# Fusing the routing of an eight-expert block into the retention stage of a two-layer kernel

## What was changed

The routing of the eight-expert block leaves its own stage and runs inside the retention stage, some groups behind it: a group's rows are normalised one step after VectorE adds the retention's result, and scattered three steps after it, by GpSimd, between the two halves of the retention's own sums. The router class, so far used by the four-expert stage, now handles the top two and their weights; its other methods (`collect`, `guess`, `settle`, `score`, `take_scores`, `place`) move with it and compute what they did. VectorE takes over the two rests of the split products (`take_rest`) from GpSimd; ScalarE takes the normalisation of the routed rows. The four projections share three PSUM banks instead of four, so that one bank is free for the gate's scores and the ranks. The rank product stands behind the first projection and the transposition, the gate's product ahead of the mixing product. SyncE waits for the tables and writes the spare fill rows before its first load of the context.

```diff
+class Router:
...
+    def __init__(self, m, k, moe, bank_score, bank_rank, rings=2):
+        self.m, self.nc, self.k, self.moe = m, m.nc, k, moe
+        top = moe.top
+        self.bank_score, self.bank_rank = bank_score, bank_rank
...
+        self.plan_tables, self.plan_tiles, self.fill_spare, self.fill_ends = plan(m, moe)
+        self.zeroed, self.made = m.sem(f"router{E}_zeroed"), m.sem(f"router{E}_made")
+        self.norm_done = m.count(f"router{E}_norm_done", 8)
+        self.guessed = m.count(f"router{E}_guessed", 2)
+        self.taken = m.count(f"router{E}_taken")
+        self.CHOICE = 5 * top + 1 + (1 if top == 2 else 0)
+        self.chosen = m.count(f"router{E}_chosen", self.CHOICE + (1 if top == 2 else 0))
+        self.powered = m.count(f"router{E}_powered")
+        self.weighed = m.count(f"router{E}_weighed", 3)
+        self.placed = m.count(f"router{E}_placed", 5)
+        self.scored, self.ranked = m.count(f"router{E}_scored"), m.count(f"router{E}_ranked")
+        self.TABLES = 7
...
+        nc.gpsimd.memset(moe.fill_rows[:, :, :, 0:moe.W - 1], 0.0).then_inc(made, 1)
+        self.plan_tables(pool)
+        pool.wait_ge(made, self.TABLES + 1)
...
+    def choose(self, dve, t):
+        if not live(t):
+            return
+        v, n, E, top = self.nc.vector, [0], self.moe.E, self.moe.top
+        link = self.linked(dve, self.chosen, t, n)
+        wide = lambda a: a.unsqueeze(2).broadcast_to([P, GR, E])
+        prefer = self.prefer[:, :].unsqueeze(1).broadcast_to([P, GR, E])
+        def find(scores, i):
+            link(v.tensor_reduce(self.best[:, i, :], scores, AX.X, ALU.max))
+            link(v.tensor_tensor(self.w[:, :, :], scores, wide(self.best[:, i, :]), ALU.is_equal))
+            link(v.tensor_tensor(self.w[:, :, :], self.w[:, :, :], prefer, ALU.mult))
+            link(v.tensor_reduce(self.widest[:, :], self.w[:, :, :], AX.X, ALU.max))
+            link(v.tensor_tensor(self.pick[:, i, :, :], self.w[:, :, :], wide(self.widest[:, :]), ALU.is_equal))
+        by_row = self.both[:, :].rearrange("p (r e) -> p r e", e=E)
+        dve.wait_ge(self.taken.sem, self.taken.at(t))
+        find(self.scores[:, :, :], 0)
+        if top == 2:
+            link(v.scalar_tensor_tensor(self.rest[:, :, :], self.pick[:, 0, :, :], -3e38, self.scores[:, :, :],
+                                        ALU.mult, ALU.add))
+            find(self.rest[:, :, :], 1)
+        dve.wait_ge(self.ranked.sem, self.ranked.at(t - 1))
+        if top == 1:
+            link(v.tensor_copy(by_row, self.pick[:, 0, :, :]))
+        else:
+            link(v.tensor_tensor(by_row, self.pick[:, 0, :, :], self.pick[:, 1, :, :], ALU.add))
+            link(v.tensor_tensor(self.narrow[:, 0, :], self.best[:, 1, :], self.best[:, 0, :], ALU.subtract))
+        assert n[0] == self.chosen.per
+    def power(self, act, t):
+        if not live(t):
+            return
+        act.wait_ge(self.chosen.sem, self.chosen.at(t))
+        self.nc.scalar.activation(self.narrow[:, 1, :], self.narrow[:, 0, :], ACT.Exp).then_inc(self.powered.sem, 1)
+    def weigh(self, dve, t, row):
+        if not live(t):
+            return
+        v, n = self.nc.vector, [0]
+        link = self.linked(dve, self.weighed, t, n)
+        dve.wait_ge(self.powered.sem, self.powered.at(t))
+        link(v.tensor_scalar(self.narrow[:, 2, :], self.narrow[:, 1, :], 1.0, None, ALU.add))
+        link(v.reciprocal(row[:, 0, :, C], self.narrow[:, 2, :]))
+        link(v.tensor_tensor(row[:, 1, :, C], row[:, 0, :, C], self.narrow[:, 1, :], ALU.mult))
+    def rank(self, pe, t):
+        if not live(t):
+            return
+        nc, E = self.nc, self.moe.E
+        pe.wait_ge(self.chosen.sem, self.chosen.at(t, self.CHOICE))
+        nc.tensor.matmul(self.bank_rank[:, 0:GR * E], self.before[:, :], self.both[:, :], start=True, stop=False,
+                         skip_group_check=True)
...
-def phase_a(m, k, dram):
+def phase_a(m, k, dram, moe):
...
-    bank_qk = k.bank[1:5]
+    bank_qk = k.bank[1], k.bank[2], k.bank[3], k.bank[1]
+    E, W, top = moe.E, moe.W, moe.top
+    router = Router(m, k, moe, k.bank[4][:, 0:GR * E], k.bank[4][:, 256:256 + (GR + 1) * E], 4)
+    row = m.sb("a_row", [P, 4, top, GR, W])
+    rT = m.sb("a_rT", [P, GT])
+    r_normed, r_turned, r_copied = (m.count("a_r_" + n) for n in ("normed", "turned", "copied"))
+    labelled = m.count("a_labelled")
+    sent = [m.sem(f"a_sent{q}") for q in range(4)]
+    begun = m.sem("a_begun")
+    per = 16 * GR * top
...
+            sp.wait_ge(router.made, router.TABLES + 1)
+            router.fill_spare(sp)
             def step(s, odd):
                 sp.wait_ge(turned.sem, turned.at(s - 2))
                 sp.dma_start(z[:, odd, :].rearrange("p (r c) -> p r c", c=C), ctx[:, group(s), :]
                              ).then_inc(z_loaded[odd], 16)
             pipelined(sp, 0, step)
+            router.fill_ends(sp)
...
+            dve.wait_ge(router.made, router.TABLES)
...
+            def rotate(t, b, j):
+                if not live(t):
+                    return
+                dve.wait_ge(projected.sem, projected.at(t, j + 1))
+                if j % 2 == 0:
+                    dve.wait_ge(summed.sem, summed.at(t - 1, j // 2 + 1))
+                nc.vector.tensor_tensor(by_batch(part[:, j, :]), by_batch(bank_qk[j][:, :]),
+                                        over_batches(k.rope_a[:, j, :]), ALU.mult).then_inc(rotated.sem, 1)
...
-                dve.wait_ge(added.sem, added.at(t))
-                for r in range(GR):
-                    i = bass.ds(t * GR + r, 1)
-                    nc.vector.bn_stats(k.stats[:, i, :], k.x[:, i, :])
-            def step(s, odd):
-                rotate(s - 2, odd)
+            def take(t):
+                if not live(t):
+                    return
+                for r in range(GR):
+                    last = nc.vector.bn_stats(router.stats[:, r, :], k.x[:, bass.ds(t * GR + r, 1), :])
+                last.then_inc(router.norm_done.sem, 1)
+            def take_rest(t, b, j):
+                if not live(t):
+                    return
+                dve.wait_ge(projected.sem, projected.at(t - 2))
+                dve.wait_ge(rounded.sem, rounded.at(t, j + 1))
+                nc.vector.tensor_tensor(rest[:, b, j, :], (xT, zT)[j][:, b, :], high[:, b, j, :], ALU.subtract
+                                        ).then_inc(split.sem, 1)
+            def step(s, q):
+                odd = q % 2
+                rotate(s - 2, odd, 0)
+                rotate(s - 2, odd, 1)
+                router.place(dve, s - 6, (q - 6) % 4)
+                rotate(s - 2, odd, 2)
+                rotate(s - 2, odd, 3)
+                router.weigh(dve, s - 6, row[:, (q - 6) % 4, :, :, :])
                 mask(s - 3, 1 - odd)
+                take_rest(s - 1, 1 - odd, 0)
                 add(s - 3, 1 - odd)
-            pipelined(dve, 3, step)
+                dve.wait_ge(added.sem, added.at(s - 3))
+                take_rest(s - 1, 1 - odd, 1)
+                take(s - 3)
+                router.collect(dve, s - 3)
+                router.take_scores(dve, s - 5)
+                router.choose(dve, s - 5)
+                router.settle(dve, s - 3, r_normed)
+            pipelined(dve, 6, step, NG, 4)
+            router.plan_tiles(dve)
...
+                pe.wait_ge(r_copied.sem, r_copied.at(t - 4))
...
-                    pe.wait_ge(rotated.sem, rotated.at(t - 1, j + 1))
+                    if j == 0:
+                        pe.wait_ge(rotated.sem, rotated.at(t - 1))
+                    if j == 3:
+                        pe.wait_ge(rotated.sem, rotated.at(t, 1))
...
+            def turn_rows(t, q):
+                if not live(t):
+                    return
+                pe.wait_ge(r_normed.sem, r_normed.at(t))
+                pe.wait_ge(copied.sem, copied.at(t + 3))
+                for r in range(GR):
+                    last = nc.tensor.transpose(tiles(bank_t, r), row[:, q, 0, r, 0:C], k.ident[:, :])
+                last.then_inc(r_turned.sem, 1)
+            def step(s, q):
+                odd = q % 2
+                turn_rows(s - 5, (q - 5) % 4)
                 project(s - 2, odd, 0)
                 turn(s - 1, 1 - odd)
+                router.rank(pe, s - 6)
                 score(s - 3, 1 - odd)
                 project(s - 2, odd, 1)
                 turn_z(s - 1, 1 - odd)
                 project_v(s - 2, odd)
+                if live(s - 5):
+                    pe.wait_ge(r_copied.sem, r_copied.at(s - 5))
+                    pe.wait_ge(router.placed.sem, router.placed.at(s - 6, 2))
+                router.score(pe, s - 5, rT)
                 mix(s - 3, 1 - odd)
-            pipelined(pe, 3, step)
+            pipelined(pe, 6, step, NG, 4)
...
+            act.wait_ge(router.made, router.TABLES)
+            def norm_rows(t, q):
+                if not live(t):
+                    return
```

(194 more changed lines are left out.)

297 lines of the change are left out of this document (96 added, 201 removed).

## The computation

```python
def _L0_xattn_ref(q, k, v, Wq, Wk, Wv):
    qh = _xpos(q @ Wq, offset=0, inverse_scale=False)
    kh = _xpos(k @ Wk, offset=0, inverse_scale=True)
    vh = v @ Wv
    L = qh.shape[-2]
    mask = _decay_mask(L, GAMMA)
    scores = jnp.einsum('bld,bmd->blm', qh, kh) * mask[None, :, :]
    return scores @ vh

def _L0_ffn_ref(x, Wg, W1, W2):
    E, H, TOPK = (8, 256, 2)
    xf = x.reshape(-1, c)
    scores = xf @ Wg
    topk_scores, topk_idx = jax.lax.top_k(scores, TOPK)
    topk_probs = jax.nn.softmax(topk_scores, axis=-1)
    combine = combine.at[jnp.arange(n)[:, None], topk_idx].set(topk_probs)
    h = jax.nn.silu(jnp.einsum('nc,ech->enh', xf, W1))
    eo = jnp.einsum('enh,ehc->enc', h, W2)
    y = jnp.einsum('ne,enc->nc', combine, eo)
...
x = x + _L0_xattn_ref(_layernorm(x, axis=-1), ctx_1024, ctx_1024, L0_xattn_Wq, L0_xattn_Wk, L0_xattn_Wv)
x = x + _L0_ffn_ref(_layernorm(x, axis=-1), L0_ffn_Wg, L0_ffn_W1, L0_ffn_W2)
x = x + _L1_xattn_ref(...)
x = x + _L1_ffn_ref(...)
```

## The kernel as it stood

| | before |
|---|---|
| time, median of 3 runs | 1677.07 us (1672.91 to 1678.17) |
| profiled execution, its own time | 1671.78 us |
| span of its records | 1670.1 us |
| mean granted TensorE clock | 0.858 |
| retention stage, first to last instruction of its groups | 24.6 to 141.4 us |
| statistics, barriers and tables up to the first scatter | 141.4 to 165.2 us |
| scatters of the routing, first to last | 165.2 to 326.6 us |
| first transfer of the experts' tiles | 333.1 us |
| PE, DVE, ACT, POOL busy in the whole span | 70%, 61%, 45%, 39% |

### One profiled run, no edit

How to read it: one execution, slowest core, us unless ns; L and a number is a source line. 1 busy time by engine, 2 the same in 40 slices (tenths; PEclk the granted TensorE clock), 3 DMA queues, 4 the chain that set the end, 5 groups by cost and what they waited for, 6 DMA issues and landing times. The chain is left out here.

```text
span 1670.1 us, 32500 instructions
## 1 busy us (share of the span) xinstructions
PE 1169.8 (70%) x9338; PEld 896.7 (54%) x9338; DVE 1016.8 (61%) x3199; ACT 748.3 (45%) x1699; POOL 649.1 (39%) x621
## 2 busy tenths in 40 slices
PE   3995333078785005998998349998999987189995
PEld 2884222067664004777676215555555655178885
DVE  5777555245443344687888527888888886255662
ACT  3661111044332015777776225666656655144441
POOL 2774777647777510000000041233333433314443
PEclk9997555589998557999999669999999998589998
DMA  5112111566553530000000011111111110465550
GB/s 135 43 33 47 54 53 53 96 162 165 151 152 95 176 85 13 14 13 19 13 13 7 14 45 15 14 23 29 30 32 26 32 26 27 112 188 167 161 165 27
DMA packets 142796, 113.74 MB, mean 68 GB/s; under 512 B 31619, under 2 KB 132102, under 8 KB 142726
## 3 DMA queue, kind: packets, MB, share of 16 engines
q1 hardware_dynamic: 128134, 80.73, 19.5%
q0 software_dynamic: 14592, 32.17, 5.6%
HBM read 68.83 MB, written 39.82 MB: 65 GB/s over the span
## 5 line engine op out<-in xcount | busy, mean ns | idle before, releaser
L2282 POOL DMA_INDIRECT results_b<-tile_y,tile_index x156 | 156.0, 1000 | 71.2 <-issue 46.1
L2152 PE MATMUL bank<-tile_down,tile_hidden 128*128 128x128 f32 x1232 | 163.5, 277 | 0.2 <-issue 0.2
L2152 PEld LDWEIGHTS bank<-tile_down,tile_hidden 128*128 128x128 f32 x1232 | 158.4, 193 | 8.4 <-issue 0.3
L1578 ACT ACTIVATE d_prob<-d_prob 128x512 f32<-128x512 f32 x128 | 80.1, 626 | 153.7 <-DVE d_prob L1296 153.5
L1646 POOL MEMSET d_keys<- 128x8192 f32 x1 | 6.9, 6924 | 360.7 <-POOLq L259 360.7
L1882 POOL DMA_INDIRECT rows_b<-route_row,route_index x128 | 122.7, 959 | 49.9 <-issue 46.3
L2282 POOL DMA_INDIRECT out_dram<-tile_y,tile_index x76 | 80.5, 1059 | 135.6 <-DVE tile_y L2251 118.3
L2138 PE MATMUL bank<-tile_x_rest,tile_w_high 128*128 128x512 f32 x230 | 105.8, 460 | 16.3 <-DVE tile_x_rest L2234 11.5
L1447 PEld LDWEIGHTS bank<-ident,d_prob 128*128 128x128 f32 x512 | 55.2, 144 | 107.7 <-ACT d_prob L1578 64.7
L1447 PE MATMUL bank<-ident,d_prob 128*128 128x128 f32 x512 | 84.8, 289 | 26.7 <-ACT d_probT L1585 26.1
L2124 PE MATMUL bank<-ident,tile_rows 128*128 128x128 f32 x232 | 38.7, 292 | 84.8 <-DMA tile_rows<-rows_b 57.7
(11 more groups left out here) (305 smaller groups left out, 3216.5 us busy)
## 6 DMA issues: line engine op xcount, KB each, us to landing
tile_rows<-rows_b SPq DMA_DIRECT2D x39, 260.0 KB, 3.0
tile_rows<-rows_e SPq DMA_DIRECT2D x19, 514.0 KB, 4.1
tile_up<-L_ffn_expert_wv_dram SPq DMA_DIRECT2D x19, 512.0 KB, 3.4
combine_got<-results_b SPq DMA_DIRECT2D x16, 512.0 KB, 4.7
tile_up<-L_ffn_W_dram SPq DMA_DIRECT2D x39, 128.0 KB
tile_down<-L_ffn_W_dram SPq DMA_DIRECT2D x39, 128.0 KB, 2.4
tile_down<-L_ffn_expert_proj_dram SPq DMA_DIRECT2D x19, 256.0 KB, 2.8
x_rows<-x_dram SPq DMA_DIRECT2D x8, 512.0 KB, 7.2
```

The lines of the kernel that those rows point to most:

```text
L1578: nc.scalar.activation(prob[:, n % 4, :], prob[:, n % 4, :], ACT.Exp, scale=SCALE).then_inc(powered.sem, 1)
L2152: last = nc.tensor.matmul(tiles(bank_y[b], r), tiles(hidden[:, b, j, :], r), down_w[:, q, j, :], start=j == 0 and r == 0, stop=j == NK - 1 ...
L2282: pool.indirect_dma_start(moe.dst[:, :], bass.IndirectOffsetOnAxis(ap=index[q][r][:, 0:1], axis=0), y[:, q, r, :], None).then_inc(sent[q], 16)
```

## Expected

VectorE was to bound the fused stage at 13.9 us a step: start near 44 us, fill 36, twelve steps 167, drain 41, last scatter at 290 to 297 instead of 326.6. Saving 31 us gave 1646 us, range 1626 to 1677.

## Measured

Slower: a run takes 1.0% more time than it did.

| | before | changed |
|---|---|---|
| time, median | 1675.60 us (1672.52 to 1678.17, 6 runs) | 1692.93 us (1687.52 to 1696.92, 6 runs) |
| ratio to before | | 1.0103, 95% interval 1.0075 to 1.013 |
| profiled execution, its own time | 1671.78 us | 1696.01 us |
| first rotation of the retention | 32.1 us | 50.3 us |
| last scatter ends | 326.6 us | 340.6 us |

The change makes the kernel 1.0% slower, 17.3 us between the medians. At the first transfer of the experts' tiles the changed kernel is 15.1 us late, so the fused stage holds the loss; the profiled execution loses another 9 us in later stages, whose code is the same and whose length differs from run to run (the changed kernel's own runs lie 9.4 us apart).

The account below looks back on a forecast made before the run.

Parts of the forecast that it names:

- The length of a full step: Fused retention and routing stage: one step takes 13.9 us, limited by VectorE, so twelve full steps take 167 us.
- The term for VectorE's chain: VectorE's work in a fused step: retention, routing, rests, small operations, gaps and product wait, 13.5 us, taken as 13.9.
- The fill: Start of the fused stage: the four steps that fill the pipeline add some 36 us.
- The start: Before the fused stage: 6.6 us memset and 5.1 us fills precede the first context load; work begins near 44 us.
- GpSimd and the drain: Fused stage: GpSimd needs 12.6 us a step; the four steps that only drain take 41 us, bound by scatters.
- TensorE isn't the limit, at full clock: Fused step: TensorE needs 6.7 us and about 2 more at full clock, so it does not bound the step.
- My strongest way to slower: Fused step: waits drop TensorE's clock to 0.50, step near 18 us, time near 1693 us; slower overall had chance 0.16.

## Review

### Why the prediction was wrong

I forecast 1646 us, a gain of 31; the kernel took 1692.9 against 1675.6 before, a loss of 17. The fused stage was said to write its last scatter at 290 to 297 us, and wrote it at 340.6; the two old stages did so at 326.6. The main cause of the outcome: what the fusion saves is used up by a typical step of 17.3 us, 3.5 us longer than the 13.8 that VectorE's chain needs without stalls and late projections, and a start that is 18 us later than before then makes the loss. With the context loaded first again, the memset behind VectorE's split of the weights and the fills behind the loop, and nothing else changed, the kernel took 1672.0 us against 1671.7 before (ratio 0.9995, 0.9977 to 1.0013): from the first rotation to the last scatter the fused stage needs 290 us, and the two old stages needed 294.

**The length of a full step: wrong, and the step that failed.** I took 13.9 us, VectorE's work of both stages and small waits. The typical step was 17.3 us. The twelve full steps, from the first scatter of all to that of the thirteenth group, took 203.0 us instead of 167, so 36 us were missing. The term for VectorE's chain was right: in one kernel with GpSimd's sums cut short, the orders of TensorE and ScalarE changed and the start put back, the typical step was 13.8 us, of which VectorE was busy 11.4, and the twelve took 165.9. That kernel, whose cut sums leave the retention uncomputed and take 2 us a step from GpSimd, took 1630.0 us against 1671.1 before. What I left out were two things that appear only when the two streams meet:

- *Stalls of VectorE against GpSimd.* VectorE's comparison of scores took 1.70 us instead of 0.19 and its pick of slots 1.17 instead of 0.23, each time until GpSimd's sum of 128 by 512 beside it had ended. In the last three groups of the same kernel, with no sum beside them, they took 0.19 and 0.22. With the sums cut to 32 of 512 columns, which leaves the retention uncomputed, both were at 0.19 and 0.23 in the full steps too, and the time fell from 1.0103 of the kernel before to 0.996 of it. I added up durations that each stage had shown alone; before, the routing had no GpSimd sums beside it, and the retention's rotations read one input from PSUM and ran beside the sums at 0.69 us. The Trainium skill ("SBUF — State Buffer", section "Who interferes with whom") says that a VectorE instruction with two SBUF inputs contends with a GpSimd instruction that reads SBUF; the trace agrees, with 1.70 against 0.19 us.
- *TensorE late and at half clock.* TensorE had to wait 6.9 us in each step for a copy that ScalarE makes only after an exponential, which waits for the end of VectorE's choice. The work after that wait ran at half clock (eight products of the score in 2.06 us instead of 1.06), and VectorE waited 1.1 and 0.4 us for projections. With filler products in that wait, and the order unchanged, the granted clock went from 0.81 to 0.97, the step from about 17.3 to 16.1 us, and the time to 1675.5 us. With rank product and exponential moved later the clock stayed at 0.82, VectorE no longer waited for projections, and the step was 16.2 us; about 0.5 us of this gain came from a shorter stall of the comparison (1.23 us).

The two overlap: with either gone the typical step is about 16 us, with both gone 13.8.

**The fill: too short by 10 us.** I gave the four steps that fill the pipeline 36 us; from the first rotation to the first scatter they took 45.7. Without stalls and late projections they still took 42.5, so most of this is a term that I made too small and not the effect of the two streams. My terms also add up to 288 us for the last scatter, below the 290 to 297 that I wrote beside them. Against that sum the last scatter was 53 us late: 6 from the start, 10 from the fill, 36 from the full steps, 1 from the drain.

**The start: right in kind, short by 6 us.** I had seen that the memset and the fills stand ahead of the first context load, and let the work begin near 44 us, which is the first rotation's 32.1 us and the 11.7 us of memset and fills; it was at 50.3. The load was issued at 38.2 us instead of 24.7, some 13.5 us later. Its data were used at 47.1, 8.9 us after the issue, where the kernel before needed 3.8. This load was issued right behind the seven fills; no run shows whether they are what made it slow.

**GpSimd and the drain: right.** GpSimd's 12.6 us a step were no limit beside a step of 17.3, and the groups that only drained took 41.6 us, against 41 forecast.

**"TensorE isn't the limit, at full clock": true, but the condition failed.** TensorE's busy time, 41.0 of 65 us, never filled the stage. It cost time by when it was released, not by how much it had to do. My strongest way to slower was a fall of the clock to 0.50 with a step near 18 us and 1693 us. The time came out there by coincidence: the granted clock was 0.81, keeping it up was worth only 1.2 us a step, and the stalls and the longer fill, which that way did not hold, make up the rest. I had given slower a chance of 0.16, far too little for a sum whose margin, 31 us, hung on a step with three engines in lock step.

**Left open.** In each of these kernels one of the twelve steps is about 2 to 4 us longer, and with rank product and exponential moved later its two neighbours are about 1 us longer too; in the changed kernel VectorE idles 3.5 us there with nothing that the profile names to wait for. And the profiled execution lost 9 us after the experts' first transfer in stages with unchanged code. No run was made for either.

### What to carry to other kernels

When two stages are fused, the sum of each engine's busy time is only a floor: look for VectorE operations with two SBUF inputs that will now run beside GpSimd's tensor operations, and follow each in-order engine to see which of its instructions, needed early by one engine, stands behind one that waits for another engine's end. A stall and a late release can hide each other, so that each edit alone seems to reach the same floor; here three different edits stopped near 16 us and two of them together reached 13.8. Try them together before taking the floor as real. And put set-up work that only the end needs (here the fill rows) behind the first loads: at the head of the stage it cost 16 us up to the last scatter, about as much as the whole measured loss of 17.

### What the runs showed of the hardware

- VectorE's cast of 128 by 512 from SBUF to SBUF took 6.74 us beside GpSimd's memset of 6.57 us, and 0.43 us without it. With the memset moved behind the cast, VectorE's subtraction of two SBUF operands took 0.69 us beside the same memset, unhindered; beside GpSimd's sums, which read SBUF, small operations with two SBUF operands took 1.0 to 2.0 us instead of 0.2. The Trainium skill ("SBUF — State Buffer", section "Who interferes with whom") says of two-input instructions that they contend with a GpSimd instruction that reads SBUF and not with one that only writes it; both traces agree.
- In the step shown of the changed kernel, VectorE's comparison is recorded from 206.59 us and GpSimd's sum from 206.89, and yet it is VectorE that ends only at 208.2, with the sum. The record's order of starts doesn't tell who waits.
- TensorE, idle for 6.9 us in a step of 17.5, came back at a granted clock of 0.50 (211.5 to 216.5 us) and was at 1.00 from 217 us on; with filler products in the wait, the clock was 0.97 on the mean of the full steps.
